# A graph-attention and expert kernel: sort products with four moving tiles, a changed passage between the layers, and a reordered router

## The chip, the cores and the metric

One core of one Trainium2 chip. The metric is device microseconds of one execution; for the kernel before it is the median of three runs.

## What is computed

The input is x (10000 x 768) with 5000 edges from src to dst, f32 throughout. First comes a two-layer graph attention on the layer norm of x, added to x; then an expert layer, again on the layer norm, and again added. The core of the reference:

```python
def gat_layer(x, W, a_src, a_dst, bias, src, dst, heads, out_c, concat):
    h = (x @ W).reshape(n, heads, out_c)
    al_s = jnp.einsum('nhc,hc->nh', h, a_src)
    al_d = jnp.einsum('nhc,hc->nh', h, a_dst)
    e = jax.nn.leaky_relu(al_s[src] + al_d[dst], NEG_SLOPE)
    ...
    alpha = ex / (z[dst] + 1e-16)
    out = jax.ops.segment_sum(h[src] * alpha[:, :, None], dst, num_segments=n)
    return out.reshape(n, heads * out_c) + bias
h = elu(gat_layer(layernorm(x), W1, ..., heads=8, out_c=96))
x = x + gat_layer(h, W2, ..., heads=1, out_c=768)
scores = softmax(xf @ gate_w)
topk_w, topk_idx = jax.lax.top_k(scores, 2)
...
y = jnp.einsum('enh,ehd->end', gelu(jnp.einsum('nd,edh->enh', xf, w1) + b1), w2) + b2
out = x + jnp.einsum('ne,end->nd', combine, y)
```

Here xf is the layer norm of x, and there are 8 experts of 48 hidden units. Only nodes with an incoming edge get more than the bias, so the kernel works per edge: it sorts the edges by target and keeps a row per edge.

## The kernel before, in words

Four functions, one for each stage, each a block of its own in which all engines start together after the last one of the stage ahead has finished. Inside a block each engine runs its own list of instructions in the order written, and semaphores tie the lists. Tiles have 128 rows (P), groups 512 (GE, four tiles TG); there are 40 edge tiles (ET), 10 edge groups (EG) and 20 node groups (NG). KC is 6, the chunks of 128 in 768.

**Sort** (`prepare_edges`, L120 to L590). The edges are sorted by target by counting: one-hot tiles on VectorE, counts on TensorE (L507), a loop of 20 steps (L526 running table, L532 look-up, ScalarE's copy of the table L581, VectorE's two comparisons L400 and L405 per tile), then a dense sorting product (`p_sort`, L541) and VectorE's final indices. Beside this, the same stage computes the target logits of the edges: POOL gathers the x rows of 40 tiles into a ring of 12 slots (L296); per tile, TensorE turns the rows (`turn`, six transposes, L464), ScalarE copies them out in two halves (`evict`, L554), TensorE multiplies (`product`, L485: six plain f32 matmuls, 12 instructions in the trace, the turned tile as 128x128 weights, 9 columns moving: eight head vectors and a column of ones for the mean). Every four tiles VectorE takes the sums and makes the means (`means`, L314, L317), with which ScalarE squares the rows (`square`, L560, six tiles behind its copies). Two calls of `target_logits` (edges of tiles 0 to 31, then 32 to 39) use POOL's power (L301) and VectorE's short steps (L324 to L330); SP stores the logits (L249). The six tiles of W1 go through the same path first, with 16 columns. Twelve tiles (EARLY) are handled ahead of the loop, ten (LOOPED) in it, nine (LATE) between it and `p_sort`, nine behind it. The low part of W1 (L426) is made on VectorE behind the sort's one-hots.

**Layer 1** (`gat_layer_1`, L593 to L1116). At the start W2 is turned (L1006) and multiplied by its two attention vectors (L1013); then ten groups of 512 edges. POOL issues the indirect gathers (x rows L664, target logits L669, node positions L674) and the layer norm's small steps (L684 to L689); ScalarE normalises (L774), TensorE turns (L1025), computes logits (L1032 for the first, narrow weights), scales (L1048, L1049, plain f32 with 8 rows), and the large products (L1032). Blocks of 128 columns leave by ScalarE (L813) and SP (`row_store`, L731); the two logits that layer 2 needs go out by `logit_store` (L736, L738), four bytes a row.

**Layer 2** (`gat_layer_2`, L1123 to L1464). SP loads the expert weights at the start (L1218, L1219: 16 transfers). POOL gathers, per tile of a group, one logit (L1180) and one row (L1182). Then a chain of VectorE, ScalarE and TensorE: softmax over runs of the same target, TensorE's spreading products (L1412) and back transposes (L1414, L1416), ScalarE's weighting of the rows (`weigh`, L1249), turns (L1423), a scan over edges (L1340), high and low halves (L1254, L1345), and the products by W2 (`unit`, L1433).

**Expert stage** (`moe_ffn`, L1467 to L1910). Twenty groups of 512 nodes. TensorE's list per group: router logits (L1835, L1837), the hidden layer in three blocks of two parts (`hidden`, nine products each, L1863), between them the sums of the router's halves (`sums`, L1844), the turn of the expert weights (`weights_turn`, L1851) and their spreading (L1856), the turns of the next group (`turn`, L1827, two PSUM banks in alternation, each copied by ScalarE L1628 and then subtracted from by VectorE L1715 for the low half), and eight output units (L1873, L1879). The order on each engine is written out by hand.

## Time and profile before

| what | value |
|---|---|
| median of three runs | 1831.73 us (1825.38 to 1834.31) |
| the profiled execution | 1829.8 us, its span 1827.7 us |
| granted TensorE clock, mean over the span | 0.937 |
| TensorE busy | 1681.4 us, 92% of the span |
| VectorE, ScalarE, POOL busy | 1053.4, 668.0, 689.7 us |

How to read it: the span is from the first to the last instruction of the profiled execution; its time also holds what lies around the span. PE is TensorE's matmul, PEld its weight load, DVE VectorE, ACT ScalarE, SPq the DMA issues of SyncE. A row of a timeline gives start, length, engine, line, operation, output and inputs, and in brackets the idle time ahead of it and what ended that. "x6" says that six equal instructions in a row share the line.

### The profile page before, as it was taken

Reading aid. Unit: us, or ns where it says so; the run is one execution under the profiler, and the core shown is the slowest. Engines: PE = TensorE matmul, PEld = TensorE weight load, DVE = VectorE, ACT = ScalarE, POOL = GpSimd, SP = SyncE. Lnnn points to the kernel's source line nnn. Section 1 sums busy time; section 2 is a strip of 40 time slices with the busy share of each in tenths; the row PEclk is TensorE's granted clock in tenths of the full one; section 3 lists DMA queues with packets and bytes.
Section 4 is the critical chain, followed back from the end, with each engine's and each line's share of the span. In section 5 each row is a group of like instructions: output and inputs, shape, how many; then the busy total and the mean of one; then the engine's idle time right before and its main releaser. Section 6 shows DMA issues by size and latency. Waiting matters only on the chain. (4 is left out here: it accounts for less than half of the span.)

```text
span 1827.7 us, 26861 instructions
## 1 busy us (share of the span) xinstructions
PE 1681.4 (92%) x9004; PEld 1453.9 (80%) x9004; DVE 1053.4 (58%) x2245; ACT 668.0 (37%) x1133; POOL 689.7 (38%) x788
## 2 busy tenths in 40 slices
PE   7999877999999998189999993999999999999999
PEld 7999865777777777178999992888888888888888
DVE  2236127877777764266766643655655655655653
ACT  2434534454545543123232311343343343343341
POOL 4113265856565500335132103434434434434430
PEclk9999758999999999579999996999999999999999
DMA  9322221222222212623232214335435435434431
GB/s 244 73 63 85 48 72 41 71 71 70 76 70 70 77 36 53 130 69 105 87 109 89 87 61 158 104 113 164 138 112 166 136 112 162 139 112 160 142 104 70
DMA packets 110335, 184.84 MB, mean 101 GB/s; under 512 B 38542, under 2 KB 69580, under 8 KB 110142
## 3 DMA queue, kind: packets, MB, share of 16 engines
q1 hardware_dynamic: 89150, 105.09, 17.9%
q0 software_dynamic: 21120, 78.91, 15.4%
q8 instruction: 38, 0.62, 0.2%
q14 instruction: 27, 0.22, 0.1%
HBM read 120.74 MB, written 63.21 MB: 101 GB/s over the span
## 5 line engine op out<-in xcount | busy, mean ns | idle before, releaser
L1879 PE MATMUL f_p_row<-w1s,f_hs 128*128 128x384 f32 x1440 | 286.3, 338 | 0.0
L1032 PE MATMUL a_p_h<-a_xt,w1s 128*128 128x512 f32 x1080 | 281.6, 412 | 0.0
L1433 PE MATMUL b_p_row<-w2s,b_xt 128*128 128x384 f32 x1440 | 273.5, 347 | 0.0
L1863 PE MATMUL f_p_h<-f_xt,w1s 128*128 128x512 f32 x1080 | 269.3, 397 | 0.0
L1433 PEld LDWEIGHTS b_p_row<-w2s,b_xt 128*128 128x128 f32 x1440 | 257.0, 194 | 0.3
L1879 PEld LDWEIGHTS f_p_row<-w1s,f_hs 128*128 128x128 f32 x1440 | 251.9, 189 | 0.0
L1032 PEld LDWEIGHTS a_p_h<-a_xt,w1s 128*128 128x128 f32 x1080 | 205.7, 197 | 42.9 <-issue 2.2
L1863 PEld LDWEIGHTS f_p_h<-f_xt,w1s 128*128 128x128 f32 x1080 | 198.7, 188 | 42.7 <-issue 0.3
L1590 POOL DMA_INDIRECT wraw<-layer,f_stage x80 | 77.6, 970 | 234.3 <-PE f_p_t L1827 231.7
L1715 DVE TENSOR_TENSOR f_xt<-f_p_t,f_xt 128x384 fp32r<-128x384 f32 x160 | 88.6, 554 | 110.7 <-ACT f_xt L1628 110.4
L1602 POOL TENSOR_TENSOR f_x<-f_x,wraw 128x768 f32<-128x768 f32 x76 | 138.6, 1834 | 22.5 <-DMA f_x<-in_x_dram 21.9
L1628 ACT ACTIVATE f_xt<-f_p_t 128x384 fp32r<-128x384 f32 x160 | 78.1, 488 | 120.3 <-PE f_p_t L1827 119.7
L1778 DVE TENSOR_TENSOR f_res<-f_p_row,f_x 128x384 f32<-128x384 f32 x160 | 88.2, 552 | 56.0 <-PE f_p_row L1879 56.0
L1254 ACT ACTIVATE b_xt<-b_agg 128x512 fp32r<-128x512 f32 x60 | 37.9, 632 | 203.0 <-DVE b_agg L1340 203.0
L296 POOL DMA_INDIRECT o_ring<-in_x_dram,o_row_i x40 | 52.1, 1302 | 144.1 <-ACT o_ring L560 139.8
L1827 PE MATMUL f_p_t<-ident,wraw 128*128 128x128 f32 x480 | 77.8, 281 | 26.4 <-ACT wraw L1622 26.4
L1622 ACT ACTIVATE wraw<-f_x,f_nmr,f_rstd 128x768 f32<-128x768 f32 x80 | 79.5, 1017 | 48.3 <-POOL f_nmr L1609 48.3
L1827 PEld LDWEIGHTS f_p_t<-ident,wraw 128*128 128x128 f32 x480 | 61.1, 145 | 37.9 <-ACT wraw L1622 27.9
L674 POOL DMA_INDIRECT a_pstage<-node_pos,a_stage x80 | 82.4, 1030 | 23.0 <-issue 23.0
L1356 DVE SCALAR_TENSOR_TENSOR b_rows<-b_p_row,b_rz,b_bias 128x384 f32<-128x384 f32 x80 | 48.2, 602 | 60.0 <-PE b_p_row L1433 59.3
L1706 DVE BATCH_NORM_STATS2 f_stats<-f_x 128x6 f32<-128x384 f32 x160 | 78.5, 547 | 6.3 <-POOL f_x L1602 6.0
L554 ACT ACTIVATE o_xcol<-o_p_t 128x384 f32<-128x384 f32 x92 | 44.4, 489 | 100.5 <-PE o_p_t L464 96.8
(294 smaller groups left out, 2895.6 us busy)
## 6 DMA issues: line engine op xcount, KB each, us to landing
f_x<-in_x_dram SPq DMA_DIRECT2D x80, 384.0 KB, 5.5
out_dram<-f_res SPq DMA_DIRECT2D x80, 384.0 KB, 5.9
layer<-a_rows SPq DMA_DIRECT2D x60, 256.0 KB, 3.1
layer<-b_rows SPq DMA_DIRECT2D x40, 384.0 KB, 2.3
o_key<-in_dst_dram SPq DMA_DIRECT2D x1, 2500.0 KB, 19.0
o_w1raw<-in_L_gnn_W_dram SPq DMA_DIRECT2D x1, 2304.0 KB, 10.0
wraw<-in_L_gnn_W_dram SPq DMA_DIRECT2D x8, 288.0 KB, 32.4
wraw<-in_L_ffn_w_dram SPq DMA_DIRECT2D x16, 144.0 KB, 9.0
```

The source lines that it names most:

```text
L674: pool.indirect_dma_start(pstage[:, W, j:j + 1], None, d["node_pos"], bass.IndirectOffsetOnAxis(ap=stage[:, W, j:j + 1], axis=0)).then_inc ...
L1032: mm = pe.matmul(out, lhs(x), rhs(y), start=start and i == 0, stop=stop and i == 2, skip_group_check=True)
L1433: mm = pe.matmul(ROW[u % 4][:, 0:HALF], xt[:, w, x, kk, t * P:(t + 1) * P], w2s[:, y, kk, h * HALF:(h + 1) * HALF], start=kk == 0 and i == ...
L1602: pool.tensor_tensor(x1[:, W, t, :], x1[:, W, t, :], raw[:, t, :], ALU.add).then_inc(added, 1)
L1622: act.activation(raw[:, t, :], x1[:, W, t, :], ACT.Identity, bias=nmr[:, t // 2, t % 2:t % 2 + 1], scale=rstd[:, t // 2, t % 2:t % 2 + 1]) ...
L1628: act.activation(xt[:, W, 0, 3 * (h % 2):3 * (h % 2) + 3, (h // 2) * P:(h // 2 + 1) * P], T[h % 2][:, 0:3 * P].rearrange("p (k j) -> p k j ...
L1706: ins = dve.bn_stats(stats[:, u, n, h, :], x1[:, W, t, h * HALF:(h + 1) * HALF])
L1715: dve.tensor_tensor(v[:, 1], T[h % 2][:, 0:3 * P].rearrange("p (k j) -> p k j", k=3), v[:, 0].bitcast(F32), ALU.subtract).then_inc(lo_out, 1)
L1778: dve.tensor_tensor(res[:, t, cols], ROW[u % 3][:, 0:HALF], x1[:, w, t, cols], ALU.add).then_inc(row_out, 1)
L1827: mm = pe.transpose(T[h % 2][:, kk * P:(kk + 1) * P], raw[:, t, (3 * (h % 2) + kk) * P:(3 * (h % 2) + kk + 1) * P], s["ident"][:])
L1863: mm = pe.matmul(H[(w + m) % 2][:], s["f1"][:, x, kk, m * P:(m + 1) * P], xt[:, w, y, kk, :], start=kk == 0 and i == 0, stop=kk == KC - 1 ...
L1879: mm = pe.matmul(ROW[u % 3][:, 0:HALF], hs[:, x, m, t * P:(t + 1) * P], s["f2"][:, y, m, cols], start=False, stop=m == FC - 1 and i == 2, ...
```

## The change

In the sort the roles of the products are exchanged: the 9 (for W1 16) columns are the weights and the turned columns of four tiles move, 512 at a time; the resulting 9 rows are copied by ScalarE (`row_copy`) and turned back by four small transposes (`back`), and the means wait for these. The six products of a four are spread over the tiles that follow. The squares stand nine tiles behind the copies instead of six. The two vectors W2 a2 are made on VectorE in the loop (`w2_vectors`), and layer 1 loses its turn and product of W2. The low part of W1 is made ahead of the loop. Layer 1's rows are 770 wide, with both logits behind the first block, stored with the last block; `logit_store` and its tensor go. The expert weights are loaded on SP in layer 1's eighth group. In layer 2 the four logit gathers stand ahead of the four row gathers, the back transposes ahead of the spreading products, the first weighting is split between ScalarE and VectorE, and the second group's softmax starts earlier. In the expert stage the router's halves are turned by four transposes and added on VectorE, the turn and spreading of the weights stand half a block later each, and the three turns of the next group stand together behind the last hidden part. Cut to its core:

```diff
-RW = D + 1
+RW = D + 2
+COL = [0] + [2 + (m + 1) * P for m in range(1, KC - 1)] + [2 + P]
...
+LAG = 9
...
+        def place(i):
+            return (i // TG, i % TG) if i < KC else (2 + (i - KC) // TG, (i - KC) % TG)
+
+        def members(z):
+            return (TG, KC - TG)[z] if z < 2 else TG
+
+        def behind(z):
+            return (TG, KC)[z] if z < 2 else KC + TG * (z - 1)
...
-                dve.wait_ge(s_prod, KC + TG * G + TG)
+                dve.wait_ge(s_back, G + 3)
                 dve.tensor_copy(lraw[:, TG * G:TG * G + TG, :],
-                                L[G % 2][:, 0:TG * (HEADS + 1)].rearrange("p (t h) -> p t h", h=HEADS + 1)).then_inc(s_lraw, 1)
+                                p_v[:, LCOL:LCOL + TG * (HEADS + 1)].rearrange("p (t h) -> p t h", h=HEADS + 1)).then_inc(s_lraw, 1)
...
+            def w2_vectors(m):
+                for n in range(2):
+                    step(dve.scalar_tensor_tensor(wjunk[:], s["wraw"][:, m, :], 1.0, a2row[:, n, :], ALU.mult, ALU.mult,
+                                                  accum_out=s["v2"][:, m, n:n + 1]))
...
-                if t in (4, 20, 36):
-                    means(2 + (t - 4) // 16)
+                if t in (18, 34):
+                    means(2 + t // 34)
+                if t == 9:
+                    dve.wait_ge(s_w2, 16 * HEADS)
+                    dve.wait_ge(s_a2, 32)
+                if t % 5 == 4 and 9 <= t < 9 + 5 * KC:
+                    w2_vectors(t // 5 - 1)
...
-            means(6)
-            dve.wait_ge(s_split, 1)
-            for kk in range(KC):
-                dve.tensor_tensor(s["w1s"][:, 1, kk, :].rearrange("p (m h r) -> p m h r", h=HEADS, r=HR),
-                                  w1raw[:, kk, :].rearrange("p (h m r) -> p m h r", h=HEADS, r=HR),
-                                  s["w1s"][:, 0, kk, :].bitcast(F32).rearrange("p (m h r) -> p m h r", h=HEADS, r=HR),
-                                  ALU.subtract)
...
+            def products(z, lo, hi):
+                n, cols = (2 * HEADS, members(z) * P) if z < 2 else (HEADS + 1, GE)
+                if lo == 0:
+                    pe.wait_ge(s_out, 2 * behind(z))
+                    wait(pe, s_lrow, z)
+                if z == 0 and lo == 0:
                     pe.wait_ge(s_amat, 1)
+                if z == 2 and lo == 0:
                     pe.wait_ge(s_vcat, 1)
+                for kk in range(lo, hi):
+                    weights = amat[:, kk, :, :].rearrange("p n h -> p (n h)") if z < 2 else vcat[:, kk, :]
+                    mm = pe.matmul(p_row9[0:n, 0:cols], weights, xcol[:, z % 2, kk, 0:cols], start=kk == 0, stop=kk == KC - 1,
+                                   skip_group_check=True)
+                if hi == KC:
+                    mm.then_inc(s_prod, 1)
+
+            def back(z):
+                n = 2 * HEADS if z < 2 else HEADS + 1
+                pe.wait_ge(s_lrow, z + 1)
+                if z == 2:
                     pe.wait_ge(s_vsum_out, 1)
+                if z > 2:
+                    pe.wait_ge(s_lraw, z - 2)
+                for t in range(members(z)):
+                    at = (TG * z + t) * n if z < 2 else LCOL + t * n
+                    mm = pe.transpose(p_v[:, at:at + n], lrow[0:n, t * P:(t + 1) * P], s["ident"][0:n, 0:n])
+                mm.then_inc(s_back, 1)
...
             def tiles(lo, hi):
                 for i in range(lo, hi):
-                    if i + 1 < NT:
-                        turn(i + 1)
-                    product(i)
+                    z, j = place(i)
+                    turn(i)
+                    if z == 1:
+                        products(0, 3 * j, 3 * j + 3)
+                    elif z > 1:
+                        if z == 2 and j == 0:
+                            back(0)
+                        if j < 3:
+                            products(z - 1, 2 * j, 2 * j + 2)
+                        else:
+                            back(z - 1)
...
+            products(ZS - 1, 0, KC)
+            back(ZS - 1)
...
+            def row_copy(z):
+                n, cols = (2 * HEADS, members(z) * P) if z < 2 else (HEADS + 1, GE)
+                act.wait_ge(s_prod, z + 1)
+                wait(act, s_back, z)
+                act.activation(lrow[0:n, 0:cols], p_row9[0:n, 0:cols], ACT.Copy).then_inc(s_lrow, 1)
...
+                if z == 1 and j == 1 or z > 1 and j == 2:
+                    row_copy(z - 1)
...
-                    if q >= 6:
-                        square(q - 6)
+                    else:
+                        if q == ET:
+                            row_copy(ZS - 1)
+                    if q >= LAG:
+                        square(q - LAG)
...
-            def logit_store(g):
-                sp.wait_ge(as_out, 2 * g + 2)
-                sp.dma_start(d["layer1"][bass.ds(g * GE, GE), D:D + 1].rearrange("(t p) o -> p t o", p=P), logit2[:, :, 0:1],
-                             allow_slow_non_contiguous=True).then_inc(st_as, 16)
...
+                extra = 0
+                if m == KC - 1:
+                    extra = 2
+                sp.dma_start(d["layer1"][bass.ds(g * GE, GE), COL[m] - extra:COL[m] + P].rearrange("(t p) j -> p t j", p=P),
+                             rows[:, m % 2, :, 2 - extra:2 + P]).then_inc(st[m % 2], 16)
...
+                if isinstance(g, int) and g == EG - 3:
+                    w1raw, w2raw = experts_raw(s)
+                    sp.wait_ge(w2_lo, 1)
+                    for h in range(EXPERTS):
+                        sp.dma_start(w1raw[:, :, h, :], a["L0_ffn_w1"][h].rearrange("(k p) u -> p k u", p=P)).then_inc(ffn_in, 16)
+                        sp.dma_start(w2raw[h * HR:(h + 1) * HR, :, :],
...
             row_store(EG - 1, 4)
             row_store(EG - 1, 5)
-            logit_store(EG - 1)
...
-            def w_turn(i):
-                for h in range(2):
-                    wait(pe, w_out, 2 * i + h - 1)
-                    for kk in range(3):
-                        mm = pe.transpose(T[h][:, kk * P:(kk + 1) * P], s["wraw"][:, i, (3 * h + kk) * P:(3 * h + kk + 1) * P],
-                                          s["ident"][:])
-                    mm.then_inc(w_turned, 1)
-
-            def w_product(i):
-                pe.wait_ge(w_out, 2 * i + 2)
-                for kk in range(KC):
-                    mm = pe.matmul(AS[:, 2 * i:2 * i + 2], wcol[:, i % 2, kk, :], s["a2"][:, kk, :], start=kk == 0,
-                                   stop=kk == KC - 1, skip_group_check=True)
-                mm.then_inc(w_prod, 1)
...
-            for h in range(EXPERTS):
-                sp.dma_start(w1raw[:, :, h, :], a["L0_ffn_w1"][h].rearrange("(k p) u -> p k u", p=P)).then_inc(ffn_in, 16)
...
-            weigh(0, 0)
+            weigh(0, 0, range(2))
...
+            dve.wait_ge(cols_out, 1)
+            for t in (2, 3):
+                dve.tensor_scalar(raw[:, 0, t, :], raw[:, 0, t, :], cols[:, 0, 0, t:t + 1], None, ALU.mult).then_inc(weighted, 1)
...
+                if kk == 3:
+                    softmax_sum(1)
+                if kk == 5:
+                    columns(1, 1)
...
             def back(G):
-                pe.wait_ge(z_done, G + 1)
-                wait(pe, decay_out, G)
-                pe.matmul(EX[:], ones[:], expo[:, 0, :], start=True, stop=True).then_inc(ex_done, 1)
+                carried_wait(pe, passed_e, z_done, G + 1)
                 for t in range(TG):
                     pe.transpose(LG[:, t:t + 1], expo[:, 1, t * P:(t + 1) * P], s["ident"][0:1, 0:1])
                 for t in range(TG):
                     mm = pe.transpose(LG[:, TG + t:TG + t + 1], run_sum[:, 1 + t * P:1 + (t + 1) * P], s["ident"][0:1, 0:1])
                 mm.then_inc(back_done, 1)
+                wait(pe, decay_out, G)
+                pe.matmul(EX[:], ones[:], expo[:, 0, :], start=True, stop=True).then_inc(ex_done, 1)
...
+                    if start:
+                        pe.wait_ge(lo_out, kk + 1)
...
-            back(1)
+                if kk == 4:
+                    back(1)
...
             def sums(g):
-                pe.wait_ge(lg16_out, g + 1)
+                carried_wait(pe, passed_t, lg16_out, g + 1)
                 for t in range(TG):
-                    mm = pe.matmul(R[:, t * EXPERTS:(t + 1) * EXPERTS], lg16[:, t * P:(t + 1) * P], sel[:],
-                                   start=True, stop=True, skip_group_check=True)
+                    mm = pe.transpose(R[:, 2 * t * EXPERTS:2 * (t + 1) * EXPERTS], lg16[:, t * P:(t + 1) * P],
+                                      s["ident"][0:2 * EXPERTS, 0:2 * EXPERTS])
                 mm.then_inc(sums_done, 1)
...
-                step(dve.tensor_copy(lg[:], R[:, 0:TG * EXPERTS].rearrange("p (t e) -> p t e", e=EXPERTS)))
+                step(dve.tensor_copy(halves[:], R[:, 0:2 * TG * EXPERTS].rearrange("p (t n e) -> p t n e", n=2, e=EXPERTS)))
+                step(dve.tensor_tensor(lg[:], halves[:, :, 0, :], halves[:, :, 1, :], ALU.add))
...
                 hidden(g, w, 1, 0)
+                hidden(g, w, 1, 1)
                 weights_turn(g)
-                hidden(g, w, 1, 1)
+                hidden(g, w, 2, 0)
                 weights_spread(g)
-                hidden(g, w, 2, 0)
-                if not last:
-                    turn(g + 1, 0)
                 hidden(g, w, 2, 1)
                 if not last:
-                    turn(g + 1, 1)
-                    turn(g + 1, 2)
+                    for h in range(3):
+                        turn(g + 1, h)
```

The low part of W1 (its new place is cut here) stands unchanged on VectorE behind the running totals (L376) and ahead of the steps on the loaded keys (L378).

## Rows read from the trace of the kernel before

**Rows 1.** Windows of the sort: us, busy time (instructions) of each engine, clock, DMA.

```profile
core 0: us, PE busy (x) PEld busy (x) DVE busy (x) ACT busy (x) POOL busy (x), PEclk, DMA share, GB/s
14.00:34.00 20.00, 19.97 (x96) 19.52 (x97) 1.63 (x1) 7.41 (x15) 10.95 (x10) 1.00 1.01 260
...
110.00:190.00 80.00, 80.00 (x381) 77.78 (x381) 43.91 (x144) 34.22 (x78) 21.98 (x17) 1.00 0.28 79
...
195.00:203.00 8.00, 8.00 (x78) 7.98 (x75) 2.08 (x12) 6.37 (x15) 1.89 (x2) 1.00 0.34 89
203.00:218.00 15.00, 15.00 (x77) 14.99 (x76) 2.04 (x8) 6.65 (x15) 5.58 (x1) 0.52 0.04 10
```

**Rows 2.** Timeline of TensorE in layer 1, 269 to 337 us.

```profile
269.22 5.56 PE L1032 MATMUL a_p_lg<-a_xt,v 128*8 128x512 f32 x18 [1.17 <-DVE a_xt L905]
...
289.75 2.07 PE L1048 MATMUL a_p_ex<-a_expo,headmap 8*128 8x512 f32 x2 [9.02 <-DVE a_expo L938]
291.62 1.91 PE L1049 MATMUL a_p_lg<-a_expo,headmap 8*128 8x512 f32 x2
...
335.19 1.12 PE L1048 MATMUL a_p_ex<-a_expo,headmap 8*128 8x512 f32 x2
336.16 1.02 PE L1049 MATMUL a_p_lg<-a_expo,headmap 8*128 8x512 f32 x2
```

**Rows 3.** Timeline of all engines at the end of the sort, 210 to 235 us.

```profile
210.00 5.58 POOL L301 TENSOR_TENSOR o_dev<-o_dev,o_half 128x32 f32<-128x32 f32 x1 [8.99 <-DVE o_dev L324]
...
214.00 1.33 PEld L464 LDWEIGHTS o_p_t<-ident,o_ring 128*128 128x128 f32 x6
...
227.74 0.23 DVE L330 TENSOR_TENSOR o_ald<-o_shift,o_dev 128x64 f32<-128x64 f32 x1 [1.44 <-POOL o_dev L301]
234.84 0.30 SPq L726 DMA_DIRECT2D a_mask<-edge_masks  x1
```

**Rows 4.** Window of layer 1's start, columns as in rows 1.

```profile
272.00:290.00 18.00, 8.98 (x45) 5.70 (x44) 12.87 (x18) 7.57 (x10) 14.02 (x20) 0.88 0.09 20
```

**Rows 5.** Groups by line, 14 to 235 us: busy us, mean ns, idle before.

```profile
L560 ACT ACTIVATE o_ring<-o_ring,o_nmean 128x768 f32<-128x768 f32 x40 | 37.1, 927 | 12.1 <-DVE o_nmean L317 12.1
...
L426 DVE TENSOR_TENSOR w1s<-o_w1raw,w1s 128x768 fp32r<-128x768 f32 x6 | 5.3, 952 | 0.0
```

**Rows 6.** Timeline of POOL and ScalarE in layer 1's start.

```profile
271.52 0.19 POOL L684 TENSOR_TENSOR a_rstd<-a_mv,a_consts 128x2 f32<-128x2 f32 x1 [1.97 <-DVE a_mv L898]
...
285.91 1.95 ACT L774 ACTIVATE a_raw<-a_raw,a_nmr,a_rstd 128x768 f32<-128x768 f32 x2 [4.33 <-POOL a_nmr L689]
```

**Rows 7.** Timeline of all engines from layer 1 to layer 2.

```profile
727.90 0.37 SPq L731 DMA_DIRECT2D layer<-a_rows  x1
...
738.72 0.58 SPq L1211 DMA_DIRECT2D b_mask<-edge_masks  x2
...
748.87 0.96 POOL L1182 DMA_INDIRECT b_raw<-layer,b_stage  x1 [0.30 <-issue]
...
757.36 0.16 DVE L1290 TENSOR_TENSOR b_lsum<-b_raw,b_dlog 128x4 f32<-128x4 f32 x1 [33.18 <-DMA b_raw<-layer,b_stage]
...
767.70 3.41 ACT L1249 ACTIVATE b_raw<-b_raw,b_cols 128x768 f32<-128x768 f32 x4 [4.42 <-DVE b_cols L1323]
```

**Rows 8.** DMA issues of the whole execution: count, median us to landing.

```profile
b_raw<-layer,b_stage POOLq DMA_INDIRECT x40, 4.3
```

**Rows 9.** Timeline of TensorE and VectorE in one group of the expert stage.

```profile
1317.49 1.05 PE L1844 MATMUL f_p_r<-f_sel,f_lg 16*128 16x8 f32 x8
1318.47 4.37 PE L1863 MATMUL f_p_h<-f_xt,w1s 128*128 128x512 f32 x18
1322.94 0.64 PE L1851 MATMUL f_p_r<-ident,f_cpad 128*96 128x128 f32 x4
...
1325.74 2.25 PE L1863 MATMUL f_p_h<-f_xt,w1s 128*128 128x512 f32 x9
1327.82 0.49 PE L1827 MATMUL f_p_t<-ident,wraw 128*128 128x128 f32 x3
...
1328.95 0.56 DVE L1715 TENSOR_TENSOR f_xt<-f_p_t,f_xt 128x384 fp32r<-128x384 f32 x1 [0.94 <-ACT f_xt L1628]
```

More of the change, by code:

```diff
@@ L188, in prepare_edges @@
         half = k.sb("half", [P, ET])
-        ald = k.sb("ald", [P, ET, HEADS])
-        shift = k.sb("shift", [P, ET, HEADS])
-        p_run, p_count, p_v, p_l = [k.ps("p_" + n) for n in ("run", "count", "v", "l")]
+        p_run, p_count, p_v, p_row9 = [k.ps("p_" + n) for n in ("run", "count", "v", "row9")]
         p_got = [k.ps("p_got0"), k.ps("p_got1")]
@@ L357, in _ @@
             ins.then_inc(s_amat, 1)
-            for n in range(2):
-                dve.tensor_copy(s["a2"][:, :, n], vec_col[:, 2 + n, :])
             dve.tensor_tensor(dst_hi[:], iota_f[:, 0:HB].unsqueeze(1).broadcast_to([P, ET, HB]),
@@ L376, in _ @@
             dve.tensor_tensor_scan(total[:], ones[0:HB, :], count[:], 0.0, ALU.mult, ALU.add).then_inc(s_total, 1)
+            dve.wait_ge(s_split, 1)
+            dve.wait_ge(s_turned, 2 * KC)
+            for kk in range(KC):
+                ins = dve.tensor_tensor(s["w1s"][:, 1, kk, :].rearrange("p (m h r) -> p m h r", h=HEADS, r=HR),
+                                        w1raw[:, kk, :].rearrange("p (h m r) -> p m h r", h=HEADS, r=HR),
+                                        s["w1s"][:, 0, kk, :].bitcast(F32).rearrange("p (m h r) -> p m h r", h=HEADS, r=HR),
+                                        ALU.subtract)
+            step(ins)
             dve.wait_ge(s_key, 16)
@@ L498, in _ @@
             mm.then_inc(s_colt, 1)
-            pe.wait_ge(s_av, 64)
-            for n in range(4):
+            pe.wait_ge(s_av, 32)
+            for n in range(2):
                 mm = pe.transpose(p_got[1][:, n * KC:(n + 1) * KC], vec_row[:, n, :], s["ident"][0:KC, 0:KC])
             mm.then_inc(s_colt, 1)
-            turn(0)
-            tiles(0, KC)
+            tiles(0, KC + TG)
             pe.wait_ge(s_onehot, 1)
@@ L513, in _ @@
             mm.then_inc(s_vsum, 1)
-            tiles(KC, KC + EARLY - 6)
+            tiles(KC + TG, KC + EARLY - 6)
             pe.wait_ge(s_total, 1)
@@ L573, in _ @@
                                     w1raw[:, kk, :].rearrange("p (h m r) -> p m h r", h=HEADS, r=HR), ACT.Copy)
-                if kk == 2:
-                    tiles(0, 2)
+                if kk % 2 == 1:
+                    tiles(kk // 2, kk // 2 + 1)
             hi.then_inc(s_split, 1)
-            tiles(2, EARLY + 1)
+            tiles(3, EARLY)
             for u in range(ET // 2):
@@ L582, in _ @@
                 if u % 2 == 1:
-                    tiles(EARLY + 1 + u // 2, EARLY + 2 + u // 2)
-            tiles(EARLY + 1 + LOOPED, ET + 6)
+                    tiles(EARLY + u // 2, EARLY + 1 + u // 2)
+            tiles(EARLY + LOOPED, ET + LAG)
 def gat_layer_1(nc, a, d, s):
@@ L834, in _ @@
             act.activation(bdef[:, 1, :], bdef[:, 1, :], ACT.Exp).then_inc(dflt, 1)
-            for i in range(KC):
-                w_evict(i)
             act.wait_ge(v2_sum_done, 1)
@@ L1244, in decay_copy, with weigh @@
                 act.activation(decay[:, W, :], EX[:], ACT.Copy).then_inc(decay_out, 1)
-            def weigh(G, W):
+            def weigh(G, W, tiles=range(TG)):
                 act.wait_ge(cols_out, G + 1)
-                for t in range(TG):
-                    act.activation(raw[:, W, t, 0:D], raw[:, W, t, 0:D], ACT.Copy, scale=cols[:, W, 0, t:t + 1]).then_inc(weighted, 1)
+                for t in tiles:
+                    act.activation(raw[:, W, t, :], raw[:, W, t, :], ACT.Copy, scale=cols[:, W, 0, t:t + 1]).then_inc(weighted, 1)
             def high(G, W, kk):
@@ L1427, in unit @@
                 t, h = u // 2, u % 2
-                if u == 0:
+                start = isinstance(g, int) and g == 0 and u == 0
+                if u == 0 and not start:
                     pe.wait_ge(lo_out, 6 * g + 6)
```

191 lines of the change are left out of this document (84 added, 107 removed).

## The prediction

> **What bounds the kernel now.** The kernel is four stages with a barrier between each: the sort (0 to 228 us of the span), layer 1 (235 to 738), layer 2 (739 to 1107) and the expert stage (1107 to 1828). A saving counts only where it shortens the chain of its own stage. I read the windows of the sort first, then its groups by line, then the timeline at each of the four places that the diff touches. The profiled execution took 1829.8 us (span 1827.7), 1.9 below the median of the three runs shown, 1831.73. The sum is made against 1829.8. A difference of 0.5%, 9 us, is about what a measurement of this kernel can tell from no change.
>
> In the sort TensorE is busy without a gap in each of the windows shown [rows 1]. It has 18 instructions per tile of 128 rows (6 transposes, 12 narrow products), and the count of instructions gives the pace: 97 weight loads in 20 us, 3.7 us a tile, in 14 to 34; 75 in 8 us, 1.9 us a tile, in 195 to 203; 76 in 15 us, 3.6 us, in 203 to 218. The clock column says 1.00, 1.00 and 0.52. The first and the last pace are the same, so I read the first stretch as running at the lower of the two levels (1.2 of 2.4 GHz) too, and 195 to 203 alone, right after the dense products of the sorting step, as at the full level. The Trainium skill ("TensorE: Matmul & The Clock Gate", Part 1) warns that clock events in a trace have been seen to be unreliable; these windows agree.
>
> **The sort's products, turned round.** Now each tile's columns are loaded as 128x128 weights and 9 or 16 columns move. After the change the 9 columns are the weights and four tiles, 512 columns, move: 6 products for four tiles instead of 48 instructions. No such instruction is in the trace with 128 rows and 9 columns. The nearest are layer 1's plain f32 products over 512 columns, a pair of instructions each: 336.16 − 335.19 = 0.97 us at full clock, 291.62 − 289.75 = 1.87 us at low clock [rows 2]. Both ends are kept, as the clock picks between them. Six transposes of a tile load weights for 1.33 us at low clock [rows 3], half of that, 0.7, at full. The four small transposes back I take as 0.5 us at full clock, 0.12 each like the eight small sums of the expert stage (their row stands in its part), and 1.0 at low. So four tiles cost 4 x 1.33 + 6 x 1.87 + 1.0 = 17.5 us at low clock against 4 x 3.7 = 14.9 before, and 4 x 0.7 + 6 x 0.97 + 0.5 = 9.1 at full. There are 46 tiles, 11.5 fours.
>
> If the clock stays low, the last tile's transposes, at 214.0 to 215.3 [rows 3], come 11.5 x 2.5 = 29 us later, at 244. If it is full throughout, other engines bind. In the loop VectorE was busy 43.9 of 80 us [rows 1], so the 80 shrink to 50 at best; the 96 us ahead of it become 96 x 9.1/14.9 = 59; the two stretches behind p_sort, 8 + 12 us, become about 17 and p_sort stays 6: 14 + 59 + 50 + 6 + 17 = 146, and with some 20 us of waits on the counting chain, which TensorE's own work covers today (an estimate), 165. What decides is the share of the stretch at full clock. I take three quarters: 244 − 0.75 x 79 = 185, which is 30 earlier. My reason is that eighteen f32r products of 128 rows by 8 columns over 512 moving columns, from 269.22, were followed by a granted clock of 0.88 over 272 to 290 [rows 2, 4]: narrow weights under 512 moving columns raised it. Not all, because in 203 to 218 the clock fell while TensorE was busy all the time, with transposes and narrow products [rows 1], and transposes remain.
>
> The Trainium skill (the same page, Part 4) says that a transpose doesn't count as activity for the clock as a product does, which the fall at 203 agrees with. By that rule alone the share would be the products' 5.8 of 9.1 us, 64%, the last transposes would come at 193 instead, and the sum to 1816.
>
> **The tail of the sort gets longer.** Before, 227.97 − 215.3 = 12.7 us passed from the last transposes to the last target logits [rows 3]. After, in order: the last 6 products (5.8 to 11.2), copy and back transposes (2), the means (0.4). ScalarE's copy of the last logits stands ahead of the squares of edge tiles 31 to 39, so square 31 (0.93, [rows 5]) waits for it; behind that square wait the first target logits on VectorE, which wait for POOL's power, 5.58 [rows 3]; behind them on VectorE stand the last means; then 8 squares, 7.4; power 1.65 and two short steps, 1. Together with some 3 us of hand-overs 28 to 33 us, 15 to 20 more than before; I take 16, as most of it would run at full clock. Sort in all: −30 + 16 = **−14**, bounds −50 + 15 = −35 and 29 + 20 = +49.
>
> The twelve 128x768 products for v2 on VectorE, 12 x 0.95 us by the same tile's subtraction [rows 5], spread over the loop of 80 us in which VectorE idles 36: nothing while the loop is paced by TensorE; if that cover is gone, up to 11 us, and this is in the 50 above. The lo-split of W1 (6 x 0.95) goes from behind the loop to ahead of the steps on the loaded keys, where VectorE waits while TensorE works through the EARLY tiles: nothing; without that wait 6 us.
>
> **Layer 1's start.** The 72 transposes and 72 products of W2, some 20 us of TensorE from 234.84, go. But the first logits wait for rows normalised by ScalarE at 285.91, released by POOL [rows 6], which issues one indirect gather behind another all the way there; once, at 271.52, POOL waited 1.97 us for VectorE, which was late behind TensorE. So **−2**, bounds 0 and −9 (less load on ScalarE around it). Logits as two more columns of a row, and two more small POOL operations on positions, 0.2 us each, run beside TensorE: nothing; without that cover 4 us over ten groups.
>
> **From layer 1 to layer 2.** The last rows are stored at 727.90, the two 4-byte-per-row logit stores go behind them, and layer 2 starts at 738.72 [rows 7]. At the end of the sort the same passage takes 234.84 − 227.97 = 6.9 us. Without logit stores: 727.9 + 0.1 + 6.9 = 734.9, −3.8. In layer 2 the last gather of the first group is issued at 748.87 and lands at 757.36, 8.5 us, with sixteen weight loads in the way; the median of that gather is 4.3 us [rows 8]: −4. From there to the first unit the change takes two products off the way to the weighted rows (1.87 us, like the pair of rows 2 at low clock), halves the weighting of 3.41 [rows 7], and lets the first unit start chunk by chunk; the next group's gather then binds, so I take 1.8 + 1.7 = 3.5 of these. −11.3. The weight loads go into layer 1's eighth group on SP, ahead of that group's mask load and row stores; SP's issue of 18 us delays these, and the row stores free a buffer of ScalarE: 0 to 6, I take 0.3. Passage **−11**, bounds −16 and −5.
>
> **The expert stage.** The eight sums, 1317.49 to 1318.47, 0.98 us, become four transposes, 0.49 at the same pace: −0.49 a group. Nine products take 1327.82 − 1325.74 = 2.08, 0.231 each, so the turn of weights waited 1322.94 − (1318.47 + 18 x 0.231) = 0.31; this goes, as nine more products now stand ahead of it [rows 9]. But three turns of the next block now follow one another without the 9 products between them. The third needs the bank of the first, which ScalarE copies and VectorE subtracts: from 1327.82 to 1328.95 + 0.56 = 1.69 us [rows 9]. The first two take 0.5, so TensorE stands for 1.2. Behind it stand all units of the block. Net +0.4 in 19 groups, −0.8 in the last: +7. ScalarE's copy of the first turn now comes later, with the second block's hidden copy and the last gelu queued behind it, and VectorE's subtraction likewise; the units wait for these, but only with their second chunk. I take **+5**, bounds −8 (the stall overlaps) and +12 (the units wait too). The sums add a step to VectorE's choice of experts, 0.2 us; the later turn covers it.
>
> Sum: −14 − 2 − 11 + 5 = −22; 1829.8 − 22 = **1808**.
>
> **Rivals.**
> *The clock stays low in the sort* (slower). Place: products of the first EARLY group, some 50 us into the span, run on at low clock. For: 8-row products at 289.75, over 512 columns, ran at low clock to their end [rows 2]; plain f32 was never seen to raise it. Against: they had 8 rows of 128. It decides from the point where four tiles take more than about 13 us. Price: +29 + 20 − 2 − 11 + 5 = +41: 1871.
> *Gain and tail cancel.* Transposes pull the clock down for half the time: last transposes at 244 − 0.5 x 79 = 204.5, −11 + 17 = +6, passage −11, start 0, expert stage +5: 1830.
> *Full clock throughout, and the three turns don't stall* since copies overlap (the stall then is worth the 0.8 a group that goes): −35 − 2 − 11 + 0 = −48: 1782.
> That a part doesn't do what it says has one place, the start of layer 1, and is in its bound of 0.
>
> **Chances.** The forecast 0.57 (own range 1790 to 1824, from sort −25 to 0, passage and expert stage each some 5 about their values), low clock 0.19, cancelling 0.12, full clock 0.12. Range 1780 to 1864: it leaves out two thirds of the low-clock case (its own 1858 to 1880) and half of the full-clock one. Faster by over 0.5% (below 1823) 0.67: the full-clock case and nearly all of the forecast's; within 0.13; slower 0.20.
>
> **What would show it.** In the changed profile: in the sort four tiles in some 9 us instead of 15 and a clock of 1.00 through most of the loop; 28 us or more from the last transposes to the last target logits; layer 1's first normalise 49 us behind its start instead of 51; layer 2 starting 7 us behind the last row store, and its first gather landing 14 us behind that; in the expert stage a gap of 1.2 us before the third turn. Wrong if fours take 17 us, or if the expert stage's period of 34.1 us moves by more than 0.6.

## The result and the profile after

The changed kernel took 1802.05 us (median of 4 runs, 1795.53 to 1803.02) beside 1830.24 us for the kernel before on the same chip: a ratio of 0.984, with a 95% interval of 0.9805 to 0.9874. It is 1.6% faster: a small difference, but the interval leaves out 1. The forecast was 1808 us, so the total came out within 6 us, but not by the terms of the sum. The stages tell where the time went. Each stage is taken from the first DMA issue of SyncE in it to that of the next one (the last one to the end of the span); the first two columns are the profiled executions before and after.

| stage | before | after | change | forecast |
|---|---|---|---|---|
| sort, to the start of layer 1 | 234.84 | 207.93 | −26.9 | −14 |
| layer 1, to the start of layer 2 | 503.9 | 500.6 | −3.3 | −2 and −3.8 |
| layer 2 | 368.6 | 373.0 | +4.4 | −7.5 |
| expert stage | 720.4 | 719.4 | −1.0 | +5 |
| span | 1827.7 | 1800.9 | −26.8 | −22 |

The sort gave twice what was forecast, the passage between the layers gave nothing in the end, and the expert stage lost nothing.

The first view is windows of the sort in the changed kernel; the columns are those of rows 1.

```profile
14.00:34.00 20.00, 18.49 (x87) 9.13 (x86) 1.47 (x1) 13.54 (x28) 10.80 (x10) 1.00 1.01 300
90.00:110.00 20.00, 17.18 (x76) 9.78 (x77) 14.04 (x67) 8.70 (x22) 2.93 (x3) 0.76 0.20 59
150.00:165.00 15.00, 14.66 (x92) 8.61 (x91) 2.26 (x13) 8.96 (x20) 3.78 (x4) 1.00 0.39 109
```

TensorE is no longer busy all the time, and VectorE is busy for 14 of 20 us in the loop where it was for 44 of 80 [rows 1]. The clock column must be checked against durations, as before the change. TensorE's timeline of the changed kernel does that, first its weight loads and its first turned product, then the steady work and the loop:

```profile
12.85 1.14 PEld L502 LDWEIGHTS o_p_t<-ident,o_both 128*128 128x128 f32 x6 [7.96 <-DMA o_both<-in_L_gnn_W_dram]
...
15.94 1.15 PEld L502 LDWEIGHTS o_p_t<-ident,o_both 128*128 128x128 f32 x6 [0.40 <-issue]
17.49 0.36 PEld L502 LDWEIGHTS o_p_t<-ident,o_both 128*128 128x128 f32 x3 [0.40 <-issue]
18.07 0.31 PEld L502 LDWEIGHTS o_p_t<-ident,o_both 128*128 128x128 f32 x3 [0.22 <-ACT o_xcol L617]
...
19.67 2.75 PE L517 MATMUL o_p_row<-o_xcol,o_amat 128*16 128x512 f32 x6
```

```profile
37.50 0.85 PE L502 MATMUL o_p_t<-ident,o_ring 128*128 128x128 f32 x6
38.28 1.89 PE L517 MATMUL o_p_row<-o_xcol,o_vcat 128*9 128x512 f32 x4
40.10 0.88 PE L502 MATMUL o_p_t<-ident,o_ring 128*128 128x128 f32 x6
...
46.70 0.84 PE L502 MATMUL o_p_t<-ident,o_ring 128*128 128x128 f32 x6
...
89.76 0.80 PE L585 MATMUL o_p_got<-o_table,o_both 80*128 80x128 f32 x2 [2.19 <-DVE o_junk L448]
90.35 1.49 PE L502 MATMUL o_p_t<-ident,o_ring 128*128 128x128 f32 x6
91.76 3.58 PE L517 MATMUL o_p_row<-o_xcol,o_vcat 128*9 128x512 f32 x4
95.28 0.44 PE L579 MATMUL o_p_run<-o_oh_lo,o_dst_hi 128*80 128x128 bf16 x2
```

At 37.5 six transposes take 0.78 us to the next start and two products 1.82, so 0.91 each; at 90.35 the same work takes 1.41 and 3.52. From 37.50 to 46.70 TensorE does a whole four of tiles, in 9.2 us. The first pair runs at the full level and the second at the low one, which the column's 0.76 for that window bears out. The clock rises before any turned product has run. Six transposes of W1 load their weights in 1.14 us at 12.85 and in 1.15 at 15.94; from 17.49 three take 0.36 and then 0.31, and the first turned product comes at 19.67. In all nine profiles with the changed sort it rises between 16 and 19 us, while TensorE turns the first tiles of W1 one after another. In the kernel before, twelve products of the old form follow the transposes of a tile, and the stretch stays at the low level, 3.7 us a tile [rows 1]. The turned products keep the level, and it falls for short stretches in the loop and after it, the longest of them where TensorE had waited: 2.19 us ahead of 89.76.

These falls go with the spread of one and the same sort. By the durations of its instructions, TensorE runs at the low level for 37 us up to its last transposes both here and in turn_split, where layer 1 starts at 207.9 and 207.3 us, and for 21 and 23 us in gather_mixed and default_late, where it starts at 200.1 and 201.0. At half the clock, the 14 to 16 us between them are 7 to 8 us, about the whole spread.

The end of the sort and the start of layer 1 on the timeline of all engines after:

```profile
174.70 0.64 PEld L502 LDWEIGHTS o_p_t<-ident,o_ring 128*128 128x128 f32 x6 [0.86 <-issue]
...
177.10 5.32 PE L517 MATMUL o_p_row<-o_xcol,o_vcat 128*9 128x512 f32 x12 [1.19 <-ACT o_xcol L617]
...
182.46 0.59 ACT L609 ACTIVATE o_lrow<-o_p_row 9x512 f32<-9x512 f32 x1 [4.49 <-PE o_p_row L517]
182.95 0.92 ACT L625 ACTIVATE o_ring<-o_ring,o_nmean 128x768 f32<-128x768 f32 x1
...
184.26 5.58 POOL L328 TENSOR_TENSOR o_dev<-o_dev,o_half 128x32 f32<-128x32 f32 x1 [14.56 <-DVE o_dev L356]
...
191.16 0.93 ACT L625 ACTIVATE o_ring<-o_ring,o_nmean 128x768 f32<-128x768 f32 x1 [7.19 <-DVE o_nmean L344]
...
200.64 0.23 DVE L362 TENSOR_TENSOR o_junk<-o_junk,o_dev 128x64 f32<-128x64 f32 x1 [1.44 <-POOL o_dev L328]
...
211.84 0.38 SPq L811 DMA_DIRECT2D layer<-a_bdef  x1
...
219.76 1.02 DVE L962 BATCH_NORM_STATS2 a_stats<-a_raw 128x6 f32<-128x384 f32 x2 [5.43 <-DMA a_raw<-in_x_dram,a_stage]
...
263.84 1.94 ACT L850 ACTIVATE a_raw<-a_raw,a_nmr,a_rstd 128x768 f32<-128x768 f32 x2 [9.91 <-POOL a_nmr L760]
```

The last transposes end at 175.3 instead of 215.3 [rows 3], and the tail behind them takes 200.87 − 175.34 = 25.5 us instead of 12.7. The chain of the tail reads as forecast: ScalarE waits for the products, square 31 stands behind its copy, POOL's power takes 5.58 us, and the last eight squares start only at 191.16. The last three rows were not forecast. ScalarE's fourth normalise of the start comes 263.84 − 207.93 = 55.9 us into layer 1; it was 285.91 − 234.84 = 51.1 [rows 6].

From layer 1 to layer 2 and in a steady group of layer 2, after:

```profile
704.23 0.69 ACT L889 ACTIVATE a_rows<-a_p_ro,a_consts 128x512 f32<-128x512 f32 x1 [0.53 <-PE a_p_ro L1122]
704.94 0.37 SPq L806 DMA_DIRECT2D layer<-a_rows  x1
708.55 0.58 SPq L1254 DMA_DIRECT2D b_mask<-edge_masks  x2
...
723.99 0.16 DVE L1327 TENSOR_TENSOR b_lsum<-b_raw,b_dlog 128x4 f32<-128x4 f32 x1 [22.68 <-DMA b_raw<-layer,b_stage]
...
750.13 5.58 PE L1478 MATMUL b_p_row<-w2s,b_xt 128*128 128x384 f32 x18
...
927.08 0.94 POOL L1225 DMA_INDIRECT b_raw<-layer,b_stage  x1 [0.30 <-issue]
...
933.70 0.16 DVE L1327 TENSOR_TENSOR b_lsum<-b_raw,b_dlog 128x4 f32<-128x4 f32 x1 [6.29 <-DMA b_raw<-layer,b_stage]
```

Layer 2 starts 3.6 us behind the last store of rows, where it started 10.8 behind it [rows 7]; its first gather has landed 15.4 us after that instead of 18.6, and the first unit starts 41.6 us into the layer instead of 52.2, as this row of the kernel before shows:

```profile
790.87 4.92 PE L1433 MATMUL b_p_row<-w2s,b_xt 128*128 128x384 f32 x18
```

All of this is better than before, and still the layer takes 4.4 us longer. Taken by the moment at which VectorE has a group's rows (L1290 before, L1327 after), the third group comes at 56.8 us instead of 60.8, so 4.0 of the 10.6 us are left there; from the third to the tenth the layer takes 234.6 us instead of 227.5, 7.1 more, and behind that another 1.3 more. The last two rows of the fence above say where to look: in a steady group the last row gather lands 6.6 us behind its issue and VectorE waits for it.

In the expert stage, TensorE's timeline of one group and its groups by line after:

```profile
1290.76 0.42 PE L1884 MATMUL f_p_r<-ident,f_lg 16*128 16x16 f32 x4
1291.11 6.44 PE L1903 MATMUL f_p_h<-f_xt,w1s 128*128 128x512 f32 x27
1297.38 0.60 PE L1891 MATMUL f_p_r<-ident,f_cpad 128*96 128x128 f32 x4
...
1302.18 0.82 PE L1867 MATMUL f_p_t<-ident,wraw 128*128 128x128 f32 x6
1303.92 0.55 PE L1867 MATMUL f_p_t<-ident,wraw 128*128 128x128 f32 x3 [0.93 <-DVE f_xt L1754]
```

```profile
L1867 PE MATMUL f_p_t<-ident,wraw 128*128 128x128 f32 x480 | 78.9, 283 | 43.9 <-ACT wraw L1661 26.2 <-DVE f_xt L1754 17.6
L1891 PE MATMUL f_p_r<-ident,f_cpad 128*96 128x128 f32 x80 | 12.0, 272 | 0.0
```

The sums take 1291.11 − 1290.76 = 0.35 us, where they took 0.98 [rows 9]; the turn of the weights no longer waits; and the third turn waits 0.93 us, in all 17.6 us over the stage. That is new, and it eats the two gains to within 0.05 us a group.

### The profile page after: what moved, and what is told of

Its sections match the earlier page's. It is cut to its first block and busy times, and to the rows that moved or that the text cites. A ratio compares the mean times of both kernels' runs of the same rounds, so it can differ in the third digit from the quotient of the medians.

```text
span 1800.9 us, 25935 instructions
## 1 busy us (share of the span) xinstructions
PE 1593.4 (88%) x8452; PEld 1295.4 (72%) x8452; DVE 1075.8 (60%) x2288; ACT 658.6 (37%) x1132; POOL 707.0 (39%) x807
## 5 line engine op out<-in xcount | busy, mean ns | idle before, releaser
L1903 PE MATMUL f_p_h<-f_xt,w1s 128*128 128x512 f32 x1080 | 263.1, 394 | 0.0
L1629 POOL DMA_INDIRECT wraw<-layer,f_stage x80 | 86.2, 1078 | 221.2 <-PE f_p_t L1867 218.7
L742 POOL DMA_INDIRECT a_pstage<-node_pos,a_stage x80 | 88.0, 1101 | 23.0 <-issue 23.0
L1015 DVE TENSOR_TENSOR a_msg<-a_p_h,a_ab 128x512 f32<-128x512 f32 x60 | 40.9, 682 | 70.9 <-PE a_p_h L1081 57.9
```

Source lines behind the costliest of these rows:

```text
L742: pool.indirect_dma_start(pstage[:, W, j:j + 1], None, d["node_pos"], bass.IndirectOffsetOnAxis(ap=stage[:, W, j:j + 1], axis=0)).then_inc ...
L1629: pool.indirect_dma_start(raw[:, t, :], None, d["layer2"], bass.IndirectOffsetOnAxis(ap=stage[:, W, t:t + 1], axis=0)).then_inc(raw_in[t], 16)
L1903: mm = pe.matmul(H[(w + m) % 2][:], s["f1"][:, x, kk, m * P:(m + 1) * P], xt[:, w, y, kk, :], start=kk == 0 and i == 0, stop=kk == KC - 1 ...
```

## Experiments

Four questions were open. Did the sort gain through the clock, and what raises it? Why did layer 1 not become shorter? Why did layer 2 become longer? And what do the wait of the third turn, the tail of the sort and the products for v2 cost? Each kernel below is the changed one with the edit shown. A kernel that ran once is read by its stages, against all profiles in which that stage is not edited, since the same code varies: with the sort as it is, layer 1 starts anywhere from 200.1 to 207.9 us in four profiles.

**The products in pieces (pieces_128).** Right sums in the bank are left out here; the work that the engines do is the same.

```diff
-                    mm = pe.matmul(p_row9[0:n, 0:cols], weights, xcol[:, z % 2, kk, 0:cols], start=kk == 0, stop=kk == KC - 1,
-                                   skip_group_check=True)
+                    for t in range(cols // P):
+                        mm = pe.matmul(p_row9[0:n, t * P:(t + 1) * P], weights, xcol[:, z % 2, kk, t * P:(t + 1) * P], start=kk == 0,
+                                       stop=kk == KC - 1, skip_group_check=True)
```

> Changed kernel with one edit: each product of the sort over 512 moving columns is cut into four of 128 columns, with the same 9-column weights. Theory (the clock rises since many columns move behind narrow weights, however they are cut): the six transposes of a tile still take 0.64 us of weight loads in most of the stage, the stage is at most 8 us longer. Rival (it takes 512 columns in one instruction): transposes take 1.33 us as before the change, and the stage is 35 us or more longer.

Layer 1 starts at 201.28, in the range of the same sort uncut. TensorE's timeline of this kernel:

```profile
37.77 0.85 PE L502 MATMUL o_p_t<-ident,o_ring 128*128 128x128 f32 x6
38.55 1.92 PE L518 MATMUL o_p_row<-o_xcol,o_vcat 128*9 128x128 f32 x16
40.40 0.87 PE L502 MATMUL o_p_t<-ident,o_ring 128*128 128x128 f32 x6
```

Sixteen pieces take 1.85 us, four wide instructions 1.82, and the transposes run at the full level. There are now 48 product instructions for four tiles, as many as before the change. So the gain comes neither from fewer instructions nor from wide ones. What raised the clock is not the turned products either, as it is up when the first of them runs: with the tile's columns moving behind nine weight columns it stays up, and with nine columns moving behind 128 it was low, and fell at 203 us, with TensorE busy all the time [rows 1]. What in the old form held it down was not taken apart.

**The default row later (default_late).**

```diff
             mask_load(0)
-            sp.wait_ge(dflt, 5)
...
-            sp.dma_start(d["layer1"][EP:EP + 1, P:P + 2], ldef[:]).then_inc(dflt, 16)
...
                 if nxt:
                     mask_load(g + 1)
+                if first:
+                    sp.wait_ge(dflt, 5)
...
+                    sp.dma_start(d["layer1"][EP:EP + 1, P:P + 2], ldef[:]).then_inc(dflt, 16)
```

> Changed kernel with one edit: SyncE issues the four stores of layer 1's default row (4-byte pieces) behind the second mask load, some 40 us into the stage, instead of 4 us into it. Theory (they collide with the first row gathers, whose landing holds POOL's chain): the first four x-row gathers land within 5 us each, POOL no longer waits for VectorE there, the first normalise of the second group's second half comes about 51 instead of 56 us behind the stage's start, layer 1 is 4 to 5 us shorter. Rival (the gathers are slow as they come right behind the sort's last transfers): no change beyond 1 us.

Layer 1 takes 494.5 us here, and 496.8 to 500.6 in six profiles without the edit, so 2 to 6 us less; in the two kernels below that hold the edit too it takes 493.1 and 493.4. The timeline shows the mechanism:

```profile
200.96 36.61 SPq L798 DMA_DIRECT2D a_mask<-edge_masks  x2
...
208.28 1.02 DVE L962 BATCH_NORM_STATS2 a_stats<-a_raw 128x6 f32<-128x384 f32 x2 [1.00 <-DMA a_raw<-in_x_dram,a_stage]
...
250.95 1.94 ACT L850 ACTIVATE a_raw<-a_raw,a_nmr,a_rstd 128x768 f32<-128x768 f32 x2 [9.91 <-POOL a_nmr L760]
```

The second gather is used 7.3 us into the layer instead of 11.8, and the fourth normalise comes 50.0 us into it instead of 55.9. In the kernel before, the stores of 4-byte pieces waited for TensorE's W2 products and came 23.4 us into the layer:

```profile
258.24 0.38 SPq L743 DMA_DIRECT2D layer<-a_bdef  x1
```

With those products gone they were issued at 211.84, 3.9 us into it and into the first row gathers, and POOL's chain waited for these. With the collision gone, layer 1 is 9.4 us shorter than in the kernel before: the 7.2 of the passage at its end, and 2.2.

**The gathers of layer 2 in alternation (gather_mixed).**

```diff
                                             bass.IndirectOffsetOnAxis(ap=stage[:, w, j:j + 1], axis=0)).then_inc(raw_in[w], 16)
-                for j in range(TG):
                     pool.indirect_dma_start(raw[:, w, j, :], None, d["layer1"],
```

> Changed kernel with one edit: in layer 2 the four logit gathers and the four row gathers of a group are issued in alternation again. Theory (four row gathers in a row land later behind the last issue, and layer 2's steady groups are bound by that landing): the last row lands about 5 us behind its issue instead of 6.6, the steady group period falls from 33.4 to about 32.4 us, layer 2 by 6 to 8 us. Rival (the longer period comes from the back transposes that now stand ahead of the spreading products on TensorE, or from rows of 770): period unchanged within 0.3 us.

Layer 2 takes 366.5 us instead of 373.0 (373.0 to 376.7 in the profiles without the edit). The timeline of a steady group:

```profile
911.93 0.95 POOL L1224 DMA_INDIRECT b_raw<-layer,b_stage  x1 [0.30 <-issue]
...
916.86 0.16 DVE L1326 TENSOR_TENSOR b_lsum<-b_raw,b_dlog 128x4 f32<-128x4 f32 x1 [4.64 <-DMA b_raw<-layer,b_stage]
```

The landing takes 4.9 us instead of 6.6 (4.6 to 5.6 over the last seven groups, instead of 5.9 to 6.9), and the steady group 32.8 us instead of 33.5 (from the third to the tenth group, (284.5 − 55.0) / 7 against (291.4 − 56.8) / 7). The fall is 0.7 us a group where 1.0 was expected; the layer's 6.5 us also holds an earlier start of the third group, 55.0 instead of 56.8. The order of the gathers was most of the cause. From the third to the tenth group the layer takes 229.5 us here, 234.6 with the rows in a row and 227.5 in the kernel before: 5.1 of the 7.1 us are the order, and the other 2.0 stay open. The back transposes and the wider rows, both left in, can be worth no more than these.

**The turns of the expert stage apart (turn_split).**

```diff
+                if not last:
+                    turn(g + 1, 0)
                 hidden(g, w, 2, 1)
                 if not last:
-                    for h in range(3):
+                    for h in range(1, 3):
                         turn(g + 1, h)
```

> Changed kernel with one edit: in the expert stage the first turn of the next group stands again between the two parts of the third hidden block, the other two behind it. Theory (the three turns in a row make TensorE wait 0.93 us in each of 19 groups): the gap ahead of the third turn goes, the group's period falls from 34.31 to about 33.4 us, the stage by 17 to 18 us. Rival (the wait only moves to the first unit, which waits for hidden halves copied behind the turn): period within 0.2 us of 34.31.

1777.04 us, a ratio of 0.969 (0.965 to 0.9728) to the kernel before. The expert stage takes 699.2 us instead of 719.4, 20 less, and the group of its turns by line reads:

```profile
L1867 PE MATMUL f_p_t<-ident,wraw 128*128 128x128 f32 x480 | 79.9, 282 | 25.8 <-ACT wraw L1661 25.8
```

The 17.6 us behind VectorE are gone; the 25.8 that stay are the prologue's, as before. A group takes 33.3 us instead of 34.3, so 19 of the 20 us are in the groups, and the rest is an earlier start of the first one. This says what the rest of the expert stage's edits are worth: the new sums and the later turn of the weights save 21 us of the 720.4, and the three turns in a row had taken 20 of them back.

**The order of the tail (tail_order).**

```diff
-                    else:
-                        if q == ET:
-                            row_copy(ZS - 1)
                     if q >= LAG:
                         square(q - LAG)
+                    if q == ET + 4:
+                        row_copy(ZS - 1)
...
                 dve.tensor_scalar(dev[:, lo:hi], dev[:, lo:hi], 1.0 / D, EPS, ALU.mult, ALU.add).then_inc(s_dev, 1)
+                if n == 0:
+                    means(8)
+                    means(9)
...
-            means(8)
-            means(9)
             target_logits(1)
```

> Changed kernel with two edits of order at the end of the sort: ScalarE squares edge tiles 31 to 35 ahead of its copy of the last nine logit rows, and VectorE takes the last two means ahead of the end of the first target logits instead of behind it. Theory (the longer tail is order alone: square 31 behind that copy, eight squares behind POOL's power of 5.6 us): from the last tile's transposes to the last target logits 14 to 17 us instead of 25.5, the sort 9 to 11 us shorter. Rival (the tail is set by the last six products and the copies behind them): at most 3 us.

From the last transposes (167.63 + 0.64) to the last target logits (183.47 + 0.23) it takes 15.4 us instead of 25.5, and layer 1 starts at 190.76. Most of the longer tail was order. The timeline of all engines:

```profile
167.63 0.64 PEld L503 LDWEIGHTS o_p_t<-ident,o_ring 128*128 128x128 f32 x6 [0.86 <-issue]
...
170.04 5.32 PE L518 MATMUL o_p_row<-o_xcol,o_vcat 128*9 128x512 f32 x12 [1.19 <-ACT o_xcol L618]
...
172.12 5.47 POOL L328 TENSOR_TENSOR o_dev<-o_dev,o_half 128x32 f32<-128x32 f32 x1 [9.46 <-DVE o_dev L356]
...
183.47 0.23 DVE L365 TENSOR_TENSOR o_junk<-o_junk,o_dev 128x64 f32<-128x64 f32 x1 [1.45 <-POOL o_dev L328]
```

POOL's power now runs beside the last products, which end at about 175.4, and no longer behind them.

**The products for v2 out of the loop (vectors_late).**

```diff
-                if t == 9:
-                    dve.wait_ge(s_w2, 16 * HEADS)
-                    dve.wait_ge(s_a2, 32)
-                if t % 5 == 4 and 9 <= t < 9 + 5 * KC:
-                    w2_vectors(t // 5 - 1)
...
             means(7)
+            dve.wait_ge(s_w2, 16 * HEADS)
+            dve.wait_ge(s_a2, 32)
+            for m in range(KC):
+                w2_vectors(m)
             target_logits(0)
```

> Changed kernel with one edit: the twelve products for v2 on VectorE, 11.5 us, go from the counting loop to the gap of VectorE ahead of the first target logits. Theory (the loop, 59 to 113 us, is now paced in turn by VectorE's comparisons and TensorE's look-ups, so work put there lengthens it): the loop ends 6 to 11 us earlier, and the sort is 3 to 8 us shorter, as the tiles behind it are then held by ScalarE and by gathers. Rival (VectorE waits for TensorE in the loop, the products cost nothing): loop and sort unchanged within 3 us.

VectorE's look-ups by line (shortest, median and longest in ns; first and last start), first in the changed kernel, then with the edit:

```profile
L448 DVE SCALAR_TENSOR_TENSOR o_junk<-o_iota_f,o_part_f,o_p_got x40: 340/344/348, 60.1 to 118.9; 128x128 f32<-128x128 f32 x40
```

```profile
L443 DVE SCALAR_TENSOR_TENSOR o_junk<-o_iota_f,o_part_f,o_p_got x40: 339/345/349, 59.9 to 104.8; 128x128 f32<-128x128 f32 x40
```

The loop ends at 104.8; without the edit it ended at 111.5 to 118.9 in six profiles. Layer 1 starts at 190.89, 9 to 17 us earlier, and even more than was expected (3 to 8). The twelve products of 0.95 us lay on the path: once TensorE is fast, VectorE and TensorE pass the loop to and fro, and work put on VectorE lengthens it. Part of the gain came through the clock: TensorE runs at the low level for 10 us up to its last transposes, where it was 21 to 37 with the products in the loop. How much of it was not separated.

**Together (four_edits, five_edits).** The first holds turn_split, gather_mixed, default_late and tail_order, the second vectors_late as well.

> Changed kernel with the edits of turn_split, gather_mixed, default_late and tail_order together. If the four places are independent the gains add: 18 to 20 in the expert stage, 6 to 7 in layer 2, 4 to 5 in layer 1, 9 to 11 in the sort, 37 to 43 us in all, about 1760 to 1765 us. Rival (they hide one another, or an earlier start collides with a transfer again): under 30 us.

> The kernel of four_edits with the edit of vectors_late as well. Theory (the products for v2 lengthen the counting loop, and VectorE's gap of 13.7 us ahead of the first target logits holds them): the loop ends some 9 us earlier and the sort 7 to 10 us, to about 1743 to 1746 us. Rival (with the shorter tail the gap is too small, and the first target logits come later for it): within 3 us of 1752.7.

1752.74 us, a ratio of 0.956 (0.9521 to 0.96) to the kernel before, and 1745.63 us, 0.952 (0.9481 to 0.9568). With four edits the median is 49 us below that of the changed kernel, more than the 37 to 43 expected: the stages are 190.1, 493.1, 366.2 and 700.7 us, and the sort had one of its earlier ends in this profile, worth up to 7 us. The fifth edit gives 7 us more, all in the sort (182.7). The gains add as far as these sums can tell, and none of them was lost to another.

## Why the prediction was right, and by what

The forecast's direction, its size and its likeliest case held: the clock rose in the sort, a longer tail gave part of it back, and 1802 lies in the case's own range of 1790 to 1824. But none of its four terms came out as stated, and their errors cancel: that the total is within 6 us is in part luck.

*The sort, −14 forecast and −27 measured.* The price of a product (0.97 taken, 0.91 measured) and of the transposes (0.7 taken, 0.78 to the next start) held. What was mis-sized is the share at full clock: three quarters were taken, and the last transposes at 175.3 stand, on the same scale from 244 to 165, for 0.87; those of gather_mixed, at 167.5, for 0.97. The step that failed is the one that kept the share down, "transposes remain": in the changed kernel the clock rose during transposes alone, and the low stretches that were left came in the loop and after it, most of them behind waits. The tail's mechanism was right in each link and its size a little high: +12.8 where +16 was taken. The rival in which the clock stays low is out, and its point of decision was the right one: four tiles take 9.2 us where TensorE is not held up, not 17.5; 9.1 had been worked out for the full clock. By the rule on transposes in the Trainium skill ("TensorE: Matmul & The Clock Gate", Part 4), by which transposes do not count as activity for the clock as products do, the last transposes would have come at 193. For these f32 transposes the trace does not agree: they came at 175.3, and the clock rose at 17.5 us, with TensorE's work since 12.85 being f32 transposes alone.

*The products for v2, "nothing while the loop is paced by TensorE".* This step failed as well, and the text had named the condition: with the clock up, TensorE no longer paces the loop alone, and the cover was gone. They cost 7 us in the fifth edit and 9 or more in vectors_late.

*Layer 1's start, −2 forecast and +4.8 measured.* The step had seen that POOL's issue chain, not TensorE, sets the start. It had not asked what else waited for TensorE's W2 products: the default row's stores did, and released early they met the gathers. default_late shows the collision, and that the 2 us were there: 2.2 without it.

*The passage, −11 forecast.* Up to the first unit its links held and were even low: the logit stores' end was worth 7.2 us in place of 3.8 (10.8 to 3.6), the first landing 3.2 in place of 4, the way to the first unit 33.5 − 26.1 = 7.4 in place of 3.5. What failed is that the sum stopped there. The forecast named the next group's gather as what binds next and still counted 3.5 us of the way; of the 10.6 us at the first unit, 4.0 are left at the third group, little more than the landing gave. And the new order of the gathers stands in every group, but what four row gathers in a row do to its landing was not priced. Layer 2 lost 7.1 us from its third to its tenth group, and the layer ended 4.4 us longer.

*The expert stage, +5 forecast and −1.0 measured.* The wait of the third turn was there, behind VectorE as forecast, and measured 0.93 where 1.2 was taken. The sums saved 0.63 a group instead of 0.49. So the sign of a small difference of three terms came out wrong, each within 0.3 us a group.

## What to carry to other kernels

A chain that is cut short releases whatever else waited for it: list every DMA and every instruction behind the removed work, and ask what each will run into. When an engine is sped up, price again all the work that was free beside it, and look at the orders written for the old pace, since here four edits of order were worth more than the change itself (49 us, up to 7 of them the sort's own spread, against 28). And a reordered issue in a loop is a cost per turn of the loop: judge it in a steady turn, not in the first.

## What was not expected of the hardware

In the changed kernel the clock went to the full level at 17.5 us, in the middle of 30 f32 transposes in a row from 12.85 us, with no product among them. With 9-column weights, sixteen instructions over 128 moving columns took as long (1.85 us) as four over 512 (1.82 us), 0.12 us for each of the sixteen, with a weight load of 0.09 us for every one of them. A pair of plain f32 instructions over 512 columns took 0.91 us with 128 rows by 9 columns and 0.97 us with 8 rows by 128 columns [rows 2]. And in the changed kernel four row gathers issued one behind the other landed 5.9 to 6.9 us behind the last issue, the same four in alternation with small gathers 4.6 to 5.6.
